# Product copy and store ahead of the next inner tile's scaling, in ScalarE's order

## The diff under test

In ScalarE's loop over the steps, the calls of `inner` for the next step's tile move from ahead of `copied(g)` to behind `copied(g)` and `stored(g - 1)`. No other engine's program changes.

```diff
                 if g in INNER_A:
                     inner_turned(INNER_A[g], 1)
-                if g + 1 in INNER_A:
-                    inner(INNER_A[g + 1])
                 if r is DOWN and s in INNER_DOWN:
                     inner_turned(INNER_DOWN[s], 5)
-                if r is DOWN and s + 1 in INNER_DOWN:
-                    inner(INNER_DOWN[s + 1])
...
                     stored(g - 1)
                 if g + 1 == DOWN.base:
                     stored(g)
+                if g + 1 in INNER_A:
+                    inner(INNER_A[g + 1])
+                if r is DOWN and s + 1 in INNER_DOWN:
+                    inner(INNER_DOWN[s + 1])
                 if g == 1:
```

## The computation

```python
def _moe_linear(x, router_w, expert_w):        # T = 4096 tokens, E = 8, K = 2, float32
    logits = x @ router_w.T
    vals, idx = jax.lax.top_k(logits, K)
    probs = jax.nn.softmax(vals, axis=-1)
    ...
    for e in range(n_exp):
        out = out + combine[:, e:e + 1] * (x @ expert_w[e].T)
    return out
g = _moe_linear(xt, router_gate, w_gate)       # 256 -> 1024
u = _moe_linear(xt, router_up, w_up)           # 256 -> 1024
inter = jax.nn.silu(g) * u
d = _moe_linear(inter, router_down, w_down)    # 1024 -> 256
```

## The kernel as it stood

| | |
|---|---|
| median of three runs | 1349.93 us (1347.79 to 1350.66) |
| the profiled execution | 1346.25 us, span 1344.5 us |
| TensorE matmul busy | 1250.9 us (93%) |
| VectorE, ScalarE, GpSimd busy | 595.7 (44%), 462.5 (34%), 447.9 us (33%) |
| DMA, from the page's 40 slices | 8 to 9 tenths in most slices from 540 to 1090 us |
| stretch 690 to 860 us (inner tiles of the first half) | PE busy 162.22 us of 170, DMA share 0.99, 397 GB/s |
| stretch 930 to 1090 us (inner tiles of the second half) | PE busy 135.06 us of 160, DMA share 0.85, 305 GB/s |

### Profiler output for the unedited kernel

The page is one execution under the profiler, slowest core; times in us unless marked ns, Lnnn a source line. Parts: engine busy times, 40 slices in busy tenths (PEclk is TensorE's granted clock), DMA queues, the critical chain, the costliest instruction groups (busy, mean ns, idle before and its releaser), DMA issues.

```text
span 1344.5 us, 18701 instructions
## 1 busy us (share of the span) xinstructions
PE 1250.9 (93%) x5412; PEld 817.1 (61%) x5412; DVE 595.7 (44%) x1549; ACT 462.5 (34%) x819; POOL 447.9 (33%) x451
## 2 busy tenths in 40 slices
PE   4999999997999999999999998999788899999992
PEld 2445548886544444444455554545777798888882
DVE  6455333558456472222244444472355562112323
ACT  2343331332322223333244544533344432222322
POOL 3000010112322223342434445331666525444430
PEclk9999999999999999999999999999889899999997
DMA  6222264451995459865899999897988865485545
GB/s 209 107 94 94 94 271 167 160 200 38 328 358 192 169 198 384 321 242 209 306 393 420 410 352 415 332 338 267 322 302 314 302 263 176 155 280 163 183 141 199
DMA packets 95602, 331.66 MB, mean 247 GB/s; under 512 B 13824, under 2 KB 27008, under 8 KB 86048
## 3 DMA queue, kind: packets, MB, share of 16 engines
q0 software_dynamic: 38880, 132.28, 28.7%
q1 hardware_dynamic: 25664, 101.41, 20.2%
q10 hardware_dynamic: 30976, 96.90, 18.2%
HBM read 200.65 MB, written 129.89 MB: 246 GB/s over the span
## 4 chain that ended last, share of the span: by engine, by line
PE 76%; DMA 10%; DVE 6%; POOL 3%; ACT 2%; issue 2%; ACTq 0%; DVEq 0%; POOLq 0%; SPq 0%
PE bank L1230 45%; DMA arena<-sorted,pos_up 6%; PE bank L1204 6%; PE bank L1050 4%; PE bank L1044 4%; PE bank L1116 3%; DMA sorted<-arena 3%; PE bank L1248 2%; PE bank L1105 2%; PE bank L1102 2%; PE bank L1072 2%; POOL arena L715 2%; PE bank L1241 2%; PE bank L1038 1%; PE bank L1025 1%
## 5 line engine op out<-in xcount | busy, mean ns | idle before, releaser
L1230 PE MATMUL bank<-arena 128*128 x2272 | 784.5, 492 | 6.9 <-ACT arena L893 4.5
L1230 PEld LDWEIGHTS bank<-arena 128*128 128x128 f32 x2272 | 419.4, 193 | 232.8 <-issue 206.6
L1774 DVE COPY arena<-bank 128x512 f32<-128x512 f32 x142 | 98.0, 690 | 279.7 <-PE bank L1230 201.7
L687 POOL DMA_INDIRECT arena<-x_d,ids x142 | 137.7, 970 | 238.4 <-PE bank L1204 177.5
L914 ACT ACTIVATE arena<-bank 128x512 f32<-128x512 f32 x142 | 84.6, 596 | 319.3 <-PE bank L1230 250.8
L1204 PEld LDWEIGHTS bank<-ident,arena 128*128 128x128 f32 x852 | 105.1, 145 | 63.6 <-issue 56.5
L1204 PE MATMUL bank<-ident,arena 128*128 128x128 f32 x852 | 130.2, 276 | 6.4 <-DMA arena<-x_d,ids 5.3
L721 POOL DMA_INDIRECT y_d<-arena,slots x71 | 76.0, 1070 | 140.7 <-ACT arena L908 136.1
L893 ACT ACTIVATE arena<-bank 128x256 f32<-128x256 f32 (+1 forms) x213 | 96.4, 452 | 72.0 <-PE bank L1204 70.5
L1857 DVE COPY arena<-bank 128x512 f32<-128x512 f32 x65 | 44.8, 691 | 146.8 <-PE bank L1204 146.1
L681 POOL DMA_INDIRECT arena<-inter_d,ids x71 | 69.1, 973 | 60.6 <-DVE slots L1725 27.7
(11 more groups left out here) (231 smaller groups left out, 1209.2 us busy)
## 6 DMA issues: line engine op xcount, KB each, us to landing
sorted<-arena ACTq DMA_DIRECT2D x142, 512.0 KB, 6.1
arena<-in_w_gate SPq DMA_DIRECT2D x16, 1024.0 KB, 7.7
arena<-in_w_up SPq DMA_DIRECT2D x16, 1024.0 KB, 8.7
inter_d<-arena ACTq DMA_DIRECT2D x32, 512.0 KB, 6.4
gate_d<-arena SPq DMA_DIRECT2D x8, 1024.0 KB, 3.9
v_d<-arena SPq DMA_DIRECT2D x8, 1024.0 KB, 3.9
arena<-gate_d SPq DMA_DIRECT2D x8, 1024.0 KB, 4.9
arena<-v_d SPq DMA_DIRECT2D x8, 1024.0 KB, 6.8
```

The lines of the kernel that those rows point to most:

```text
L687: pool.indirect_dma_start(rows_in[b], None, x2_d[0:known, :], indexed(ids[r][:, s:s + 1]))\
L1230: ins = pe.matmul(bank[4 + 2 * (g % 2) + h][:, 0:w], rows_t[g % 2][:, k * P:(k + 1) * P], w_sb_all[:, ds(slab * SLAB + (k * width + h * w) ...
L1774: dve.tensor_copy(y_s[g % Y_SLOTS][:, 512:1024], bank[5 + 2 * (g % 2)][:, :])\
```

## Measured

Run time went up by 4.2%.

The changed kernel takes 1408.4 us (median of four runs, 1402.97 to 1411.63) against 1350.09 us before: a ratio of 1.0419, 95% interval 1.0386 to 1.0453. That is 58 us slower, above the top of the predicted range. The instructions are the same on every engine, and on ScalarE alone their order differs.

A forecast was written before the change was run, and what follows sets the result against it. It took TensorE with saturated DMA to bound the gate and up stage, a loop through gathers the down stage. 53 us late less 25 left about 28 lost; less 8 gained, 20 us slower: 1370 us, from 1352 to 1391.

The forecast's parts named there:

- The size of the waits: Gate and up stage: scaling behind the product's end makes even tiles 2.7 us late, odd some 3.9, 53 us in all.
- the 25 us taken off: Gate and up stage: an estimate for already late tiles and DMA gaining slack, leaving about 28 us lost of 53.
- The row it leaned on: Gate and up stage, before the change: 15.0 us of TensorE weight-load waits on VectorE's second pass, over nine waits.
- The gain in the down stage: Down stage: scatter no longer waits for the silu, next odd tile's gathers about 1 us sooner; 8 us gained.
- The way to a faster kernel that the prediction thought strongest: Gather waits set the first stage and hide late tiles; down loop 1 us shorter a tile; about 1338 us; faster: 0.08.

## Looking back

### Why the prediction was right in direction and too small

**The main cause, shown.** In ScalarE's program the copy of a product waits for TensorE to finish that product, so a scaling put behind it cannot run beside the product any more. TensorE wants the scaled tile half a product later. All 16 inner tiles of the gate and up stage now come late: the matmuls wait 50.2 us for them, where four waits took 7.8 us before, and behind 13 of the 16 waits TensorE's work runs slower for a while, at a granted clock of 0.50 in the 5.3 us behind one of them. Reordering this stage alone gave 1421.14 us against 1350.75; holding the scaling back to the product's end in the old order, without moving the copy, gave 1396.56.

**The size of the waits was right.** The prediction added copy, scaling and VectorE's passes to the product's end and had tiles 2.7 and 3.9 us late, 53 us over 16 tiles. The trace shows mostly 2.36 and 3.64 us, 50.2 us in all.

**The step that failed was the 25 us taken off.** The prediction argued that tiles already late, and DMA that was nearly always busy, would give back about half of the 53 us; the 25 was an estimate that no row gives. Only the 7.8 us of old waits of the matmuls came off, leaving about 42. The row it leaned on, 15.0 us over nine waits, was of weight loads, which also stand idle while the matmuls ahead of them still run: in the same stage they waited 15.9 us and the matmuls 7.8. Nor did the busy DMA mean that TensorE was waiting for data. This is the row of the trace before for that stretch, and its last three numbers are the granted clock, the DMA share and GB/s, so that the share is 1.00, and the 0.99 in the table of the kernel before is the clock:

```profile
690.00:860.00 170.00, 162.22 (x673) 93.78 (x672) 80.08 (x155) 81.38 (x130) 78.25 (x81) 0.99 1.00 397
```

TensorE was busy 162.22 of the 170 us. From the first to the last of the stage's tiles it idled 7.8 us in all (185.61 less 177.82), which is its four old waits for inner tiles, so no slack in DMA could have given back more.

**A term was missing: the clock.** The prediction priced the waits alone and put what runs behind them at nothing more. Behind a wait of 3.64 us eight transposes took 1.97 us instead of 1.04 and the other half of the product 3.62 instead of 1.88, at a granted clock of 0.50. The first stage grew by 65.9 us; its waits, without that of the first tile, grew by 40 (50.2 - 2.36 - 7.8), and the other 26 are longer busy time for the same matmuls, at a granted clock of 0.87 over the stage instead of 0.99. Over the whole kernel TensorE is busy 24.3 us longer. Transposes of the identity run in the waits kept the clock at 1.00, and the kernel fell from 1408.4 to 1378.41 us with that additional work; 24 of these 30 us stand in the first stage (last tile at 898.22 instead of 922.46 us). With both set right the sum closes: 50.2 less 7.8 of waiting, 26 for the clock, less the 10 us gained in the down stage, make the 58 us measured.

The Trainium skill, page "TensorE: Matmul & The Clock Gate", section "HAM oscillation — how this bites in real kernels", describes a kernel whose bursts of matmuls alternate with waits for DMA, so that the array falls to the low clock and each burst starts cold. This trace agrees for 13 of the 16 waits, with waits for VectorE in DMA's place: behind those 13 the eight transposes took longer than the 1.09 us that they took behind the other three, and behind nine of them 1.97 us.

**The gain in the down stage was right in its mechanism and a little small.** The scatter, freed from the inner tile ahead of it, lets the next gathers go sooner: the prediction said by about 1 us for an odd tile, and from the start of the silu to the first gather the trace shows 3.60 us before and 2.69 after. The prediction counted 8 us; the stage became 10 us shorter in the changed kernel, and with this half of the change alone the kernel took 1334.94 us, 16 us less than before. Of the 10 us, 4.9 are less busy time of TensorE for the same matmuls (109.89 instead of 114.83 us, at a granted clock of 0.97 instead of 0.92) and the rest less idling; whether the higher clock shortened the loop or only followed from it is not shown. The two halves alone, 70 slower and 16 faster, add up to 55 of the 58 us measured.

**The way to a faster kernel that the prediction thought strongest came in its second half only.** It had waits for gathers set the first stage, so that the late tiles hide in them. The matmuls waited for VectorE's product of the tile at all 16 tiles, mostly by the same 2.36 or 3.64 us, and no scaling waited for a gather there. The shorter down loop did come. The 1338 us that it named does not follow from its 1 us a tile, which makes 16 us over 16 tiles.

### What to carry to other kernels

Before a call is moved in an engine's program order, look for what the call ahead of it waits for: a copy of a product is a wait for the end of that product. Here the same reordering paid where a loop through gathers set the pace and TensorE had time to spare (the down stage, busy 114.83 of 132.19 us before, 16 us gained), and cost where TensorE had next to none (the first stage, busy 177.82 of 185.61 us before, 70 us lost), so such moves are judged stage by stage. A short wait of TensorE can cost the low clock behind it as well, here some 26 us beside 40 us of waiting.

### What was not expected of the hardware

The clock fell behind some of these short waits and stayed up behind others, and their length alone does not tell which. In the old order with the scaling held back to the product's end, the waits were about 1.88 us for even and 3.15 for odd tiles in turn: the eight transposes took 1.09 us behind every short one, and behind the eight long ones a time that fell steadily from 1.85 to 1.34. In the changed kernel they took from 1.09 to 1.72 us behind waits of 2.36, and behind one wait of 3.63 the clock stayed up (transposes 1.09, the half product behind them 1.88, as before the change). Where extra transposes cut the idling to 0.62 to 1.62 us, the transposes behind it took 1.09 or 1.10.
